# An earlier identity, maxima over two banks, last steps by 128 tokens and a new order of calls in a two-layer decoder

**Trace summary.** One profiled execution on the slowest core, in us unless ns is written; L12 is line 12 of the kernel. 1 busy time (PEld: TensorE's weight loads), 2 busy tenths in 40 slices (PEclk: granted clock), 3 DMA queues, 4 the chain that ended last, 5 costly groups with the idle time before them and its releaser, 6 DMA issues.

```text
span 143.0 us, 3354 instructions; the slowest of 8 cores (141.6 to 143.0 us)
## 1 busy us (share of the span) xinstructions
PE 129.4 (90%) x1352; PEld 88.1 (62%) x1352; DVE 88.8 (62%) x261; ACT 78.7 (55%) x181; POOL 20.8 (15%) x55
## 2 busy tenths in 40 slices
PE   6999999989877999999889788998996999999890
PEld 2266766947654665679668555785664755456760
DVE  0608999393896875645875776846796961644240
ACT  3235438359615968896939684021814979723150
POOL 8300000002004200202000364000102000134500
PEclk9999999999999999999999999999999999999999
DMA  3999692000000000000000000000000000000000
GB/s 68 200 310 322 208 342 102 5 0 5 2 0 0 5 0 0 5 0 0 0 0 0 5 2 5 0 5 5 0 0 0 0 0 5 0 2 2 0 0 23
DMA packets 2340, 5.81 MB, mean 41 GB/s; under 512 B 507, under 2 KB 1300, under 8 KB 2068
## 3 DMA queue, kind: packets, MB, share of 16 engines
q1 hardware_dynamic: 2324, 5.59, 12.7%
HBM read 5.52 MB, written 0.07 MB: 39 GB/s over the span
## 4 chain that ended last, share of the span: by engine, by line
PE 76%; DVE 13%; ACT 5%; issue 2%; POOL 0%; DVEq 0%; ACTq 0%; POOLq 0%
PE bank L1168 12%; PE bank L1151 9%; PE bank L1340 5%; PE bank L1361 4%; PE bank L1349 4%; PE bank L1163 3%; DVE shift L879 3%; PE bank L1318 3%; PE bank L1172 3%; PE bank L1452 3%; PE bank L1514 3%; PE bank L1231 3%; PE bank L1246 2%; DVE win_probs L928 2%; PE bank L1431 2%
## 5 line engine op out<-in xcount | busy, mean ns | idle before, releaser
L1151 PE MATMUL bank<-zeros 128*128 128x512 bf16 x72 | 22.9, 428 | 1.3 <-POOL zeros L334 1.3
L360 POOL TENSOR_TENSOR X<-X,rows 128x256 f32<-128x256 f32 x6 | 4.4, 726 | 75.3 <-DVE xn L755 75.3
L441 ACT ACTIVATE lnv<-mv,eps 128x2 f32<-128x2 f32 x14 | 4.1, 296 | 20.1 <-DVE mv L750 20.0
L879 DVE TENSOR_REDUCE shift<-bank 128x4 f32<-128x308 f32 x32 | 12.9, 470 | 1.0 <-PE bank L1318 0.9
L1151 PEld LDWEIGHTS bank<-zeros 128*128 128x128 bf16 x72 | 7.4, 112 | 7.9 <-issue 3.7
L1340 PE MATMUL bank<-q_stack,k_stack 100*103 100x256 f32 (+1 forms) x48 | 10.0, 313 | 0.0
L870 DVE SCALAR_TENSOR_TENSOR q_stack<-bank,pack_b,q_stack 32x256 fp32r<-32x256 f32 x16 | 7.1, 477 | 4.5 <-ACT q_stack L512 4.4
L760 DVE TENSOR_TENSOR X<-X,bank 128x256 f32<-128x256 f32 x10 | 4.2, 420 | 8.2 <-PE bank L1172 7.0
L1168 PE MATMUL bank<-xnT_row,pack_b 128*128 128x256 f32 x32 | 7.9, 388 | 1.2 <-ACT xnT_row L454 0.9
L1340 PEld LDWEIGHTS bank<-q_stack,k_stack 100*103 100x103 f32 (+1 forms) x48 | 6.5, 169 | 3.5 <-ACT probs L525 1.5
L525 ACT ACTIVATE probs<-bank,mask_col 103x512 f32<-103x512 f32 (+1 forms) x12 | 7.8, 683 | 1.4 <-PE bank L1340 1.3
(11 more groups left out here) (206 smaller groups left out, 274.9 us busy)
## 6 DMA issues: line engine op xcount, KB each, us to landing
pack_b<-in_pack_b SPq DMA_DIRECT2D x1, 1272.5 KB, 11.3
pack_e<-in_pack_e SPq DMA_DIRECT2D x1, 1038.5 KB, 14.4
pack_a<-in_pack_a SPq DMA_DIRECT2D x1, 709.5 KB, 7.8
pack_c<-in_pack_c SPq DMA_DIRECT2D x1, 514.0 KB, 11.1
pack_d<-in_pack_d SPq DMA_DIRECT2D x1, 481.0 KB, 12.4
pack_a<-in_pack_a SPq DMA_DIRECT2D x1, 400.0 KB, 5.6
pack_m<-in_pack_m SPq DMA_DIRECT2D x1, 328.0 KB, 8.6
X<-in_x SPq DMA_DIRECT2D x2, 128.0 KB, 3.2
```

The lines of the kernel that those rows point to most:

```text
L879: dve.tensor_reduce(shift[b][:, c, g, 0:GH], bank[b][g][:, 0:GK].rearrange("p (h k) -> p h k", k=S2), AX.X, ALU.max).then_inc(xa_max[b], 1)
L1151: pe.matmul(target[:, :], zeros[:, 0:P], zeros[:, :], start=True, stop=True)
```

**Old kernel.**

| what | value |
|---|---|
| time, median of 3 | 145.25 us |
| profiled execution: its time / span of the slowest core | 144.75 us / 143.0 us |
| TensorE busy | 129.4 us, 90% |
| of it filler products (72) | 22.9 us |
| VectorE / ScalarE / GpSimd busy | 88.8 / 78.7 / 20.8 us |
| chain that ended last: TensorE / VectorE / ScalarE | 76% / 13% / 5% |
| maxima of the cross-attention, 32 reductions of 4 x 77 | 12.9 us, 470 ns each |

**Reference program.**

```python
# x (2, 512, 128), ctx (2, 77, 128); LN = layer norm without weights
x = x + attn0(LN(x))        # RMS-normed rotary heads, window of 32 tokens, pairs of heads mixed
x = x + xattn0(LN(x), ctx)  # 16 heads of 8, softmax over 77 keys
x = x + ffn0(LN(x))         # gelu(x @ w1 + b1) @ w2 + b2, 128 -> 512 -> 128
x = x + attn1(LN(x))        # causal linear attention of silu(q), silu(k), tanh-form gate, LN, @ Wo
x = x + xattn1(LN(x), ctx)
x = x + ffn1(LN(x))
# ffn1: eight expert encoders; h = relu(x @ W_enc + b_enc); recon = h @ W_dec + b_dec
#   losses = mean((recon - x)**2); adp = connected_idx[argmin(losses)]   one choice per batch row
#   x @ W_base + b_base + relu(x @ W_down[adp] + b_down[adp]) @ W_up[adp] + b_up[adp]
```

**Modification.**

- The first 64 KB of pack `a`, the identity, become a transfer with a semaphore of its own. The second half of `x` and the rotary tables are issued from ScalarE's queue; packs `c`, `d`, `e` wait for the first keys. Four semaphores for constants become one.
- The four banks of a half are one PSUM tensor, and the maxima of the cross-attention are reduced for two banks in one instruction.
- In the last step of the second half, transposes, copies, bias products and encoders work on 128 tokens each, in separate banks, and the biases no longer wait for the new `x`.
- TensorE, VectorE and ScalarE call their steps in a new order, with the fillers in other places. `cross_setup(1)`, the keys and values of the second cross-attention, moves behind the feed-forward.

```diff
-WARM_START = 10
+WARM_START = 8
@@ sync
-            for b in HALVES:
-                sp.dma_start(X[b][:, :, :], ...).then_inc(x_in[b], 16)
-            sp.dma_start(packs["a"][0][:, 0:first], d["pack_a"][:, 0:first]).then_inc(pack_in["a"], 16)
-            sp.dma_start(packs["a"][0][:, first:], d["pack_a"][:, first:]).then_inc(tables_in, 16)
+            sp.dma_start(X[0][:, :, :], ...).then_inc(x_in[0], 16)
+            sp.dma_start(packs["a"][0][:, 0:P], d["pack_a"][:, 0:P]).then_inc(ident_in, 16)
+            sp.dma_start(packs["a"][0][:, P:first], d["pack_a"][:, P:first]).then_inc(pack_in["a"], 16)
...
+            sp.wait_ge(k_done[0], 1)
             for key in ("c", "d", "e"):
@@ scalar: the first two lines are called ahead of everything
+            def second_inputs():
+                act.dma_start(X[1][:, :, :], ...).then_inc(x_in[1], 16)
+                act.dma_start(packs["a"][0][:, first:], d["pack_a"][:, first:]).then_inc(tables_in, 16)
...
+            def copy_last(c):
+                act.wait_ge(xnT_ps[1], LN_F1 + 1 + c)
+                act.activation(xnT[1][:, WIN + P * c:WIN + P * (c + 1)], bank[1][LAST_XNT[c]][:, tok(c)], ACT.Copy,
+                               accum_out=x_sum[:, 1 + c:2 + c]).then_inc(xnT_done[1], 1)
@@ scalar, feed-forward of the first layer
             invert_sums(1, 0)
+            rsqrt_ln(0, LN_F0)
+            copy_xnT(0, LN_F0)
+            rsqrt_ln(1, LN_F0)
             gelu_tables()
+            copy_xnT(1, LN_F0)
             gelu(0, FIRST)
             gelu(0, LAST)
-            log_exp_tables()
-            rsqrt_ln(1, LN_F0)
-            cross_keys(1)
-            copy_xnT(1, LN_F0)
-            gelu_tables()
             gelu(1, FIRST)
             gelu(1, LAST)
+            gelu_tables()
             log_exp_tables()
             rsqrt_ln(0, LN_ATT1)
             rsqrt_ln(1, LN_ATT1)
+            cross_keys(1)
             copy_xnT(0, LN_ATT1)
+            silu_tables()
             copy_xnT(1, LN_ATT1)
-            silu_tables()
@@ vector, cross_maxima
-                for g in range(NG):
-                    dve.wait_ge(xa_ps[b], (NG * NC + 1) * l + NG * c + g + 1)
-                    dve.tensor_reduce(shift[b][:, c, g, 0:GH], bank[b][g][:, 0:GK].rearrange("p (h k) -> p h k", k=S2),
-                                      AX.X, ALU.max).then_inc(xa_max[b], 1)
+                for g in (0, 2):
+                    dve.wait_ge(xa_ps[b], (NG * NC + 1) * l + NG * c + g + 2)
+                    dve.tensor_reduce(shift[b][:, c, g:g + 2, 0:GH],
+                                      banks[b][:, g:g + 2, 0:GK].rearrange("p g (h k) -> p g h k", k=S2),
+                                      AX.X, ALU.max).then_inc(xa_max[b], 2)
@@ tensor, start
-                pe.wait_ge(x_in[0], 16)
-                keep_warm(bank[0][0], 4)
-                pe.wait_ge(pack_in["a"], 16)
+                pe.wait_ge(ident_in, 16)
...
             start_warm()
+            keep_warm(bank[0][0], 1)
             transpose_xn(0, LN_ATT0)
-            keep_warm(bank[0][1], 1)
+            keep_warm(bank[0][1], 4)
+            project_heads(0, LN_ATT0, 'a')
             transpose_xn(1, LN_ATT0)
-            project_heads(0, LN_ATT0, 'a')
@@ tensor, feed-forward
             ffn_hidden(0, LAST)
-            cross_output(1, 0)
-            keep_warm(bank[1][0], 1)
-            cross_setup(1)
-            transpose_xn(1, LN_F0)
-            ffn_output(0)
             ffn_hidden(1, FIRST)
             ffn_hidden(1, LAST)
+            ffn_output(0)
             ffn_output(1)
+            cross_setup(1)
             expert_products()
@@ tensor, end
             encoder_bias(0)
+            keep_warm(bank[0][0], 1)
             cross_output(1, 1)
-            keep_warm(bank[0][0], 1)
             transpose_xn(0, LN_F1)
-            keep_warm(bank[0][2], 2)
-            encoder_bias(1)
-            encoders(0)
-            transpose_xn(1, LN_F1)
+            last_bias(0)
+            keep_warm(bank[0][1], 1)
+            encoders()
+            last_bias(1)
+            transpose_last(0)
+            transpose_last(1)
             gram(0)
-            encoders(1)
+            last_encoder(0)
+            keep_warm(bank[0][2], 1)
+            last_encoder(1)
+            own_base()
             gram(1)
             own_down()
-            own_base()
             losses()
-            keep_warm(bank[0][0], 6)
+            keep_warm(bank[0][0], 1)
             own_up()
```

More of the change, by code:

```diff
@@ L105, in sems @@
             return [sem(f"{name}_{b}") for b in range(NB)]
-        bank = [[ctx.enter_context(nc.psum_tensor(f"bank{b}{i}", [P, 512], F32)) for i in range(4)]
-                for b in range(NB)]
+        banks = [ctx.enter_context(nc.psum_tensor(f"banks{b}", [P, 4, 512], F32)) for b in range(NB)]
+        bank = [[banks[b][:, i, :] for i in range(4)] for b in range(NB)]
         packs = {}
@@ L206, in decoder_kernel @@
         loss_gram = sb("loss_gram", [P, 2])
-        x_sum = sbs("x_sum", [P, 1])
+        x_sum = sb("x_sum", [P, 1 + NC])
+        x_total = sb("x_total", [P, 1])
         loss_bias = sb("loss_bias", [P, NE])
@@ L284, in decoder_kernel @@
         NOW = slice(WIN, WIN + T)
+        GRAM_BANK = (1, 0)
+        LAST_XNT, LAST_ENC = (0, 3), (2, 1)
         def tok(c):
@@ L333, in _ @@
         def _(pool):
-            pool.memset(zeros[:, :], 0.0).then_inc(zeros_set, 1)
+            pool.memset(zeros[:, :], 0.0).then_inc(constants_set, 1)
             for i, value in enumerate((1e-5, 1e-6, 4e-5)):
[L336 to L340, removed]
+                pool.memset(eps[:, i:i + 1], value).then_inc(constants_set, 1)
+            pool.memset(xnT_row[:, 0:WIN], 0.0).then_inc(constants_set, 1)
+            pool.memset(kT_row[:, 0:WIN], 0.0).then_inc(constants_set, 1)
+            pool.memset(ones[:, :], 1.0).then_inc(constants_set, 1)
+            pool.memset(ones_b[:, :], 1.0).then_inc(constants_set, 1)
             for b in HALVES:
@@ L426, in _ @@
         def _(act):
+            def second_inputs():
+                first = columns(PACK_A)[0]["cos"][0]
+                act.dma_start(X[1][:, :, :], d["x"][T:2 * T].rearrange("(c p) e -> p c e", p=P)).then_inc(x_in[1], 16)
+                act.dma_start(packs["a"][0][:, first:], d["pack_a"][:, first:]).then_inc(tables_in, 16)
             def log_exp_tables():
@@ L580, in encode @@
             def encode(b):
-                act.wait_ge(enc_ps[b], 1)
                 for c in range(NC):
+                    act.wait_ge(enc_ps[b], c + 1 if b else 1)
                     act.activation(hx[b][:, c, :].rearrange("p (n x) -> p n x", n=2)[:, :, 0:P],
-                                   halves(bank[b][1])[:, c, :].rearrange("p (n h) -> p n h", n=2), ACT.Relu
+                                   halves(bank[b][LAST_ENC[c] if b else 2])[:, c, :].rearrange("p (n h) -> p n h", n=2), ACT.Relu
                                    ).then_inc(enc_done[b], 1)
@@ L627, in _ @@
             window_exp(1, 3)
-            rsqrt_ln(0, LN_X0)
             window_probs(1, 0)
+            copy_oT(0)
             window_probs(1, 1)
-            copy_xnT(0, LN_X0)
             window_probs(1, 2)
             window_probs(1, 3)
+            rsqrt_ln(0, LN_X0)
+            copy_outputs(1, 0)
+            copy_outputs(1, 1)
+            copy_xnT(0, LN_X0)
             cross_queries(0, 0, FIRST)
             cross_queries(0, 0, LAST)
-            copy_outputs(1, 0)
-            copy_outputs(1, 1)
             copy_oT(1)
@@ L688, in _ @@
             log_exp_tables()
+            split_queries(1)
             rsqrt_ln(0, LN_GATE)
@@ L715, in _ @@
             cross_probs(1, 1, 5)
+            invert_sums(1, 1)
             rsqrt_ln(0, LN_F1)
-            invert_sums(1, 1)
+            log_exp_tables()
+            copy_xnT(0, LN_F1)
             square_x(0)
-            copy_xnT(0, LN_F1)
             rsqrt_ln(1, LN_F1)
@@ L722, in _ @@
             square_x(1)
-            copy_xnT(1, LN_F1)
+            copy_last(0)
+            copy_last(1)
             encode(1)
@@ L1037, in _ @@
             normalise(1, LN_ATT0)
+            group_gains()
+            mix_pairs()
+            rotate(0)
             window_room(0)
-            rotate(0)
-            mix_pairs()
-            group_gains()
             normalise_heads(0)
@@ L1044, in _ @@
             window_room(1)
+            normalise_heads(1)
             window_maxima(0, 0)
@@ L1057, in _ @@
             window_maxima(1, 3)
+            window_outputs(0, 0)
+            window_outputs(0, 1)
             add_to_x(0, 1, 1)
@@ L1060, in _ @@
             normalise(0, LN_X0)
-            padding_mask()
+            window_outputs(1, 0)
+            window_outputs(1, 1)
             cross_queries(0, 0, FIRST)
@@ L1079, in _ @@
             norm_stats(0, LN_F0)
+            padding_mask()
+            cross_outputs(1, 0)
             normalise(0, LN_F0)
-            route_table()
-            cross_outputs(1, 0)
```

(115 more changed lines are left out.)

129 lines of the change are left out of this document (62 added, 67 removed).

**After the run.** The kernel now needs 3.1% more time.

The changed kernel takes 150.09 us (median of 6 runs, 148.56 to 150.85) against 145.34 us for the kernel before beside it: 1.0309 times as long, with a 95% interval of 1.0255 to 1.0363. The profiled execution took 148.56 us, with a span of 146.8 us.

What follows compares the result with a forecast made beforehand. TensorE was seen as busy 90% of the span, much of it filler, with waits in three stretches held by things the change moves. The gains sum to 3.3 us of 145.25 us, giving 141.9 us, range 139.6 to 144.2 us.

Steps and rivals of the forecast that it cites:

- The start gains 0.7 us: Before the first projections: identity transferred alone and at most nine fillers ahead let transposes begin near 5.5 us, saving 0.7 us.
- The opposite case: At the first projections: fewer fillers leave TensorE at 1.2 GHz, doubling both halves, about 147.5 us; chance of slower 0.07.
- The feed-forward gains 1.2 us: Between feed-forward halves: one table load after both are normalised, less the cross-attention setup moved onto the path; net 1.2 us.
- The end gains 0.8 us: Last block: encoders by 128 tokens start the second Gram product earlier, adapter products behind, six fillers cut to one; 0.8 us.
- Paired maxima gain 0.3 us: Maxima reductions: pairing saves the fixed cost of half of them, though the first waits for two products; 0.3 us.
- The other new orders gain 0.3 us: Remaining new orders of steps, beyond start, feed-forward, end and paired maxima: taken together at 0.3 us saved.

**Why the prediction was wrong.**

I forecast 141.9 us, 3.3 us faster. It is 4.75 us slower, and the main cause is the start: TensorE idles there for the new transfers, the weights land later, and the first half's projections run wholly or partly at the 1.2 GHz level, 2.55 to 3.78 us over the cores instead of 1.97 us. With the old start alone put back, its transfers and its fillers, the changed kernel took 146.95 us instead of 150.09 us, and the new start alone made the kernel before slower, 148.25 us against 145.47 us.

How the loss falls on a core differs. In the profiled execution the slowest core took 15.08 us to its first keys and then fell to 1.2 GHz a second time, in the linear attention; the next slowest took 17.51 us to its first keys and did not fall again.

- **"The start gains 0.7 us" was wrong in sign.** The stage up to the first keys took 17.00 us instead of 13.91 us. With the identity in a transfer of its own the transposes were to begin near 5.5 us; they began at 5.72 to 8.94 us over the cores, and on the slowest core those 64 KB took 6.3 us to land. I reckoned that the remaining 336 KB of weights would land about as soon as 400 KB had, though I wrote that a second queue ran beside them. They landed 8.1 us after their issue instead of 5.6 us. And I took the fillers ahead as dead time, to be cut. They were bridging the wait: without them TensorE stood still for 2.88 us on the slowest core, and its next products ran at half speed. With the old fillers alone the stage took 16.5 us, with the old transfers alone 15.6 us, with both 13.1 us.
- **The opposite case had the right mechanism and too small a chance.** It named fewer fillers, a clock at 1.2 GHz in the first projections and 147.5 us. It lacked the later landing, and a kernel with the old fillers alone, 148.57 us, stayed slower than one with the old transfers too, 146.95 us.
- **"The feed-forward gains 1.2 us" was wrong.** The feed-forward took 9.27 us against 9.29 us, and with the first cross-attention, from which the first half's hidden products moved over, 30.60 us against 29.82 us. No table is loaded between the halves any more, but the products of the setup of the second cross-attention, moved behind the outputs, stand at 74.13 us in the changed trace, on the path of the linear attention's projections, which begin 1.3 us later behind the feed-forward (3.99 us against 2.67 us). I had named that price and set it too low. The linear attention's 0.3 us (32.92 us against 33.22 us) come behind this, with its new order.
- **"The end gains 0.8 us" was right in mechanism and a little small:** the last block took 12.35 us against 13.46 us, although the base product waited for GpSimd's sum, as forecast.
- **"Paired maxima gain 0.3 us" was wrong:** in a kernel with the old start and 15 more fillers the two cross-attentions took 21.28 and 21.90 us with one bank at a time, paired 21.33 and 21.90 us.
- **"The other new orders gain 0.3 us" was wrong.** The two cross-attentions became 0.80 and 1.19 us longer. In the second, VectorE adds the second half's block to X ahead of all the first half's maxima, where before one of their two batches came first, and TensorE's order changed there too; that these orders are the reason was read from the traces and not tried alone, and for the first the cause stays open. With the old transfers and fillers put back, the new order of the start did reach the first keys 0.8 us sooner than before, 13.08 us against 13.91 us.
- **A second fall of the clock was not foreseen.** In the linear attention TensorE fell to 1.2 GHz on the slowest core, which made that stage 35.84 us instead of 32.92 us; with the old start, two cores fell there. Four fillers inside the run of 64-column products, with the old start, ended these falls in the traced execution and took the time from 146.95 to 146.09 us, though the intervals of the two overlap. What brings the falls stays open: with TensorE's old order of the linear attention five cores fell, ahead of the second block of that run, and the time was 149.91 us.

With the old start and these four fillers 146.09 - 145.44 = 0.65 us are left over the kernel before beside it, as the stages have it: in that kernel the cross-attentions lose 2.0 us, the filled linear attention 0.4 us and the window attention 0.2 us, and the start gains 1.1 us and the last block 0.95 us, together 0.55 us.

**What to carry to other kernels.**

Before you cut fillers or issue a transfer from a second queue, look at which wait the fillers bridge and what lands last behind it: here a wait of 2.88 us was left open, and the work behind it then ran at half speed. A new order changes where TensorE waits, and can change the clock with it: TensorE's old order of the linear attention, among the new orders of the other engines, came with a fall on five cores. Look at the granted clock of every core and not at busy time, because one fallen core in eight sets the time: with the old start and the four fillers one core ended at 146.3 us, the others by 143.0 us. Price moved work at its new place before you book the gain at its old one.

**What the runs showed that was not expected.**

- The clock fell while TensorE had work without a break: on the slowest core it was busy from 90.76 us on, fell at 96.50 us and stayed at 1.2 GHz until 103.30 us, all 6.80 us busy. Ahead of the fall stood a run of products of 64 columns, and ahead of that a wait of 1.11 us. The Trainium skill ("TensorE: Matmul & The Clock Gate", Part 1) says that the throttled state is the default and activity releases it; the start agrees, with fillers of 0.43 us ahead of the rise and 0.22 us after it.
- Where the clock rises late, the column of the granted clock does not show it. On core 2 of the changed kernel it reads 1.00 from 10 to 15 us, while TensorE was busy for 4.89 us with 12 products, eight of them the first projections in 3.78 us instead of 1.97 us, and the first clock record stands at 16.0 us; there the length of a product tells the level, and the column does not:

```profile
10.00:15.00 5.00, 4.89 (x12) 1.00 0.98 308
```

- Without a fall the stages from the first cross-attention to the second repeat to 0.06 us across the cores of a run (the second cross-attention 21.76 to 21.79 us in the changed kernel), so a stage tells more of an order than the time of the whole, which went from 148.56 to 150.85 us in one kernel.
